# Three filler products in place of two behind each step of a recurrence

## The edit

The loop behind each step's product issues three fillers where it issued two. The filler itself (384 columns, same operands, same bank) stays, and so does all else.

```diff
                           start=False, stop=False, skip_group_check=True).then_inc(s["step"], 1)
 
 
-                for _ in range(2):
+                for _ in range(3):
                     pe.matmul(bank(g, NCH - 1)[:, 0:KEEP_UP], g.ident_b[:, :], g.pick_expert[:, 0:KEEP_UP], start=True, stop=True)
                 if tail_at(t, 2) is not None:
                     outputs(tail_at(t, 2))
```

## What the kernel has to compute

```python
def step(carry, xs):
    r, state = carry
    qt, kt, vt = xs
    r = decay * r + kt * vt
    retained = (qt * r).reshape(B, D)
    inp = retained @ Wi.T + bi
    gate = jax.nn.sigmoid(inp @ Wg.T + bg)
    blended = gate * state + (1.0 - gate) * inp
    state = jnp.tanh(blended @ A.T + inp @ Bm.T)
    out = state @ Wo.T + bo
    return ((r, state), out)
```

## Baseline

| what | value |
|---|---|
| time, median of 3 runs | 1450.57 us (1449.52 to 1453.63) |
| time of the profiled execution | 1451.19 us |
| its span | 1449.3 us |
| TensorE matmul busy | 1254.1 us (87%), 8321 instructions |
| VectorE busy | 872.4 us (60%) |
| ScalarE busy | 710.6 us (49%) |
| GpSimd busy | 386.1 us (27%) |
| fillers (L1303) | 256 in 128 steps, 97.7 us, mean 483 ns |
| mean granted TensorE clock of the run | 0.868 |

### One profiled run, no edit

How to read it: one execution, slowest core, us unless ns; L and a number is a source line. 1 busy time by engine, 2 the same in 40 slices (tenths; PEclk the granted TensorE clock), 3 DMA queues, 4 the chain that set the end, 5 groups by cost and what they waited for, 6 DMA issues and landing times. The chain is left out here.

```text
span 1449.3 us, 24472 instructions
## 1 busy us (share of the span) xinstructions
PE 1254.1 (87%) x8321; PEld 927.6 (64%) x8321; DVE 872.4 (60%) x1833; ACT 710.6 (49%) x1674; POOL 386.1 (27%) x439
## 2 busy tenths in 40 slices
PE   1999999969999936999966977997699999979977
PEld 0888888757777723454554544785477776648855
DVE  6444443448888887111147884455588888855556
ACT  1566666616877823122214653453255555434535
POOL 3122222332333321000012552342123223133421
PEclk9999999958999976655558997799599999979988
DMA  4000000010000000000000000001000000000001
GB/s 140 1 1 2 1 0 1 1 48 15 15 29 15 0 10 0 0 0 1 1 17 11 17 7 12 2 3 33 16 16 15 31 15 1 1 12 2 2 16 30
DMA packets 14589, 19.63 MB, mean 14 GB/s; under 512 B 6688, under 2 KB 10656, under 8 KB 14368
## 3 DMA queue, kind: packets, MB, share of 16 engines
q1 hardware_dynamic: 14496, 18.41, 4.2%
HBM read 17.36 MB, written 1.05 MB: 13 GB/s over the span
## 5 line engine op out<-in xcount | busy, mean ns | idle before, releaser
L912 DVE TENSOR_TENSOR f_h_lo<-f_h,f_h_hi 128x512 fp32r<-128x512 f32 x128 | 124.4, 972 | 21.5 <-ACT f_h_hi L845 18.4
L543 DVE TENSOR_TENSOR f_h_lo<-f_h,f_h_hi 128x512 fp32r<-128x512 f32 x144 | 118.7, 864 | 26.0 <-ACT f_h_hi L522 25.8
L1711 DVE TENSOR_REDUCE a_top<-psum 128x8 f32<-128x1024 f32 x64 | 78.4, 1224 | 92.0 <-PE psum L1478 92.0
L2003 ACT ACTIVATE a_probs<-psum,a_neg_top 128x128 f32<-128x128 f32 x256 | 90.5, 367 | 79.1 <-DVE a_neg_top L2083 75.0
L837 ACT ACTIVATE f_silu<-psum 128x512 f32<-128x512 f32 x128 | 75.9, 593 | 88.1 <-PE psum L69 88.1
L1852 POOL TENSOR_TENSOR a_probs<-a_probs,a_rden 128x512 f32<-128x512 f32 x64 | 66.5, 1040 | 191.9 <-DVE a_rden L2089 191.9
L513 ACT ACTIVATE f_h<-psum,f_bias 128x512 f32<-128x512 f32 x144 | 97.5, 686 | 40.2 <-PE psum L69 40.0
L67 PE MATMUL psum<-f_h_hi,f_w_hi 128*128 128x512 f32 (+1 forms) x272 | 110.1, 405 | 5.6 <-DVE f_h_lo L912 5.1
L1604 ACT ACTIVATE a_probs_t<-psum 128x1024 f32<-128x1024 f32 x64 | 65.5, 1024 | 95.1 <-PE psum L1491 95.1
L1298 PEld LDWEIGHTS psum<-a_gs,a_w_raw 128*128 128x128 f32 x256 | 61.7, 297 | 73.5 <-DVE a_gs L1200 72.5
L905 DVE TENSOR_TENSOR f_h<-f_silu,psum 128x512 f32<-128x512 f32 x128 | 87.4, 683 | 35.4 <-ACT f_silu L837 33.7
(11 more groups left out here) (274 smaller groups left out, 3225.8 us busy)
## 6 DMA issues: line engine op xcount, KB each, us to landing
f_raw<-in_f_w SPq DMA_DIRECT2D x9, 514.5 KB, 3.5
f_raw<-in_f_w SPq DMA_DIRECT2D x8, 544.0 KB, 3.4
a_qk<-in_a_w SPq DMA_DIRECT2D x4, 512.0 KB, 5.5
f_raw<-in_f_w SPq DMA_DIRECT2D x8, 192.0 KB, 2.3
ctxt<-in_ctx_t SPq DMA_DIRECT2D x1, 1024.0 KB, 5.7
out_x<-x_rows SPq DMA_DIRECT2D x1, 1024.0 KB, 5.1
pick_raw<-in_pick_expert SPq DMA_DIRECT2D x1, 512.0 KB, 4.8
a_w<-in_a_w SPq DMA_DIRECT2D x2, 256.0 KB, 3.3
```

The source lines that it names most:

```text
L543: dve.tensor_tensor(m.h_lo[q][:, h], m.h[q][:, h], m.h_hi[q][:, h].bitcast(F32), ALU.subtract).then_inc(s[f"h_lo{q}"], 1)
L912: dve.tensor_tensor(m.h_lo[q][0:size, h], m.h[q][0:size, h], m.h_hi[q][0:size, h].bitcast(F32), ALU.subtract).then_inc(s[f"h_lo{q}"], 1)
L2003: last = act.activation(probs[k % 4][:, cols], bank(g, S0 + k % 2)[:, cols], ACT.Exp, bias=neg_top[k % 2][:, j:j + 1], accum_out=den[k % 2 ...
```

## Expected

The prediction took the recurrence's serial ring of 128 steps, paced by TensorE's granted clock, as the bound: 1450.6 us less 25 (24 from steps at half, about 1 behind them) is about 1426 us; 1420 to 1460 us in 8 cases of 10.

## Timing with the edit

Change in run time: -1.7%.

| | kernel before | changed kernel |
|---|---|---|
| time, median of 4 runs | 1452.1 us (1449.52 to 1454.63) | 1426.91 us (1425.35 to 1431.26) |
| span of the profiled execution | 1449.3 us | 1424.8 us |
| mean granted TensorE clock | 0.868 | 0.912 |
| first to last step's product (L1298) | 583.9 to 728.7 us: 144.8 us | 583.4 to 703.3 us: 119.9 us |

The ratio of the times is 0.9831 (95% interval 0.9802 to 0.9861): the kernel became 1.7% faster.

What follows compares the result with a forecast made beforehand.

Steps and rivals of the forecast that it cites:

- The fillers are off the ring and matter by the clock alone: In the recurrence, nobody reads the fillers; they can change only TensorE's granted clock: steps 0.90 us at full, 1.12 at half.
- The third filler fits into the idle 0.18 us at the full level: In each recurrence step, a third filler of about 0.16 us fits TensorE's 0.18 us idle gap and costs nothing.
- The third filler holds the clock: In the recurrence, TensorE's busy share rises from about 0.8 to nearly 1, so the clock should hold; likely, not sure.
- Some 113 steps run at half and save 0.21 us each, 24 us: In the recurrence, some 113 of 128 steps ran at half clock; each saves 0.21 us at full, 24 us together.
- About 1 us more in the products just behind the recurrence: Products just behind the recurrence save about 1 us more, if they begin at the full clock level.
- The way to a slower kernel, 1468 us: In the recurrence, the clock falls anyway and the third filler delays 113 steps by 0.1 to 0.2 us; slower: chance 0.24.

## Looking back

### Why the prediction was right

The main cause is TensorE's granted clock in the recurrence, whose 128 steps are a ring of VectorE's product, TensorE's product and ScalarE's tanh. Before, the clock fell to 0.50 at about 597.9 us and stayed there; with the third filler it is 1.00 to the end of the steps. A step takes 0.90 us at the full level and 1.12 us at half, the 128 steps went from 144.8 to 119.9 us, and the whole kernel from 1452.1 to 1426.91 us. The forecast was 1426 us.

- *The fillers are off the ring and matter by the clock alone.* Shown: without any filler a step at half takes 1.12 us, as with two, and at the full level a step takes 0.90 us with two and with three.
- *The third filler fits into the idle 0.18 us at the full level.* Shown: it takes 0.17 us, and ScalarE's wait for the step's product is 0.71 us in either kernel.
- *The third filler holds the clock.* This was called likely and not sure, and it is shown: with the third filler as the only difference the clock holds for the 120 us of the steps. With two fillers for the first 32 steps and three for the rest, the clock fell, then rose about 7 us after the third came in, and stayed for 80 us; an output product lies in these 7 us, so what lifted it stays open. The number of products doesn't decide it: with three fillers of 256 columns the clock fell and the kernel took 1447.1 us, with two of 512 the clock held, but for one short dip, and the kernel took 1423.86 us. Whether it goes by the columns or by the idle time that they leave in a step isn't told apart at the full level.
- *Some 113 steps run at half and save 0.21 us each, 24 us.* Right: the clock had fallen by the seventeenth step. Plain steps take 0.905 us on average at the full level and 1.119 us at half, and 112 steps at 0.214 us are 24.0 us. The recurrence won 24.9. The rest is in the three interruptions by an output product: the four steps around the first took 6.38 us before (617.51 to 623.89) and 5.23 us after (613.23 to 618.46), 0.3 us less beyond the gain of four plain steps.
- *About 1 us more in the products just behind the recurrence, if they begin at the full level.* This term was mis-sized. They took 1.65 us before (731.62 to 733.27) and 1.47 us after (706.12 to 707.59), 0.2 us less. TensorE has nothing to do for 2.05 us while the last states are split into two parts, and the clock falls as the products begin. Stretches of the changed kernel (length; busy time and count of PE, PEld, DVE, ACT, POOL; clock, DMA share, GB/s):

```profile
704.00:706.00 2.00, 0.07 (x1) 0.00 (x0) 1.00 (x1) 0.96 (x1) 0.00 (x0) 1.00 0.00 0
706.00:708.00 2.00, 1.47 (x3) 0.64 (x3) 0.07 (x1) 0.37 (x1) 0.00 (x0) 0.59 0.00 0
```

That the total came out so closely is in part luck: the interruptions by output products, which the sum had left out, gave 0.9 us, about what this term missed.

- *The way to a slower kernel, 1468 us.* It had two halves: that three fillers don't hold the clock, and that the third then delays a step by 0.1 to 0.2 us. The first didn't happen. The second was too dear: where the third filler came in at half, from step 32 on, it delayed a plain step by 0.08 us (1.20 us for 1.12), so that 113 steps would have added 9 us and not 17.

The Trainium skill, on the page "Perfetto Trace Analysis", section "Matmul Optimizations", says that the matmul engine "dynamically scales power based on utilization", so that matmuls should run back to back. The traces agree as far as the granted clock shows it: with TensorE idle for 0.18 us ahead of every step's product the clock fell to 0.50, and with that gap filled it stayed at 1.00.

### What to carry to other kernels

Where a serial ring of small products runs through TensorE, read the granted clock by stretches before anything else: here it set a step to 0.90 or 1.12 us, with the same instructions on the ring. Products that nobody reads can be put into the wait of such a ring to keep the clock; size them so that they just end before the ring's next operand is there at the full level, and look at what they cost at half as well. Don't go by their number: two of 512 columns did what three of 384 did, but for one dip of the clock, and three of 256 did what two of 384 did.

### What the runs showed that was not expected

- TensorE can look busy and be at half: the page of the kernel before gives it 9 tenths and more in the recurrence's four slices, with the modelled latencies counted in, while the clock is 0.6 in the first and 0.5 in the others. Just before the fall it was busy for 1.65 us in 2.
- The clock doesn't move only once. With three fillers of 256 columns it came back behind two of the three output products and fell again about 10 us later.
- With two fillers of 384 columns the full level lasted for some 13.7 us in one execution (584.2 to 597.9 us) and some 10.2 us in another, with three from step 32 on, before it fell; with no filler it fell within the first 4 us of the steps. A short look at the start of such a loop would have called the two fillers enough.
